# Last layer of a four-layer graph network: gates transposed in 64-row groups, squares taken from PSUM, gate copies per graph

**Profile.** The page is one execution under the profiler, slowest core; times in us unless marked ns, Lnnn a source line. Parts: engine busy times, 40 slices in busy tenths (PEclk is TensorE's granted clock), DMA queues, the critical chain, the costliest instruction groups (busy, mean ns, idle before and its releaser), DMA issues. The chain is left out here.

```text
span 2655.0 us, 92276 instructions
## 1 busy us (share of the span) xinstructions
PE 2611.6 (98%) x31532; PEld 2408.1 (91%) x31532; DVE 2088.3 (79%) x6042; ACT 2104.8 (79%) x7621; POOL 1035.2 (39%) x1549
## 2 busy tenths in 40 slices
PE   8999999999999999999999999999999999999997
PEld 8999999999999999999999999888888888888886
DVE  6877778787777777777777777687878878788786
ACT  6777777777777777777777777788888888888886
POOL 3454454544454444554444545312122121222212
PEclk9999999999999999999999999999999999999998
DMA  2222222222222222122222122211121211212121
GB/s 82 67 63 63 67 59 67 61 67 76 67 59 67 63 63 67 59 83 65 63 63 67 59 67 63 68 47 54 57 62 49 62 53 58 59 52 62 49 62 40
DMA packets 231552, 164.70 MB, mean 62 GB/s; under 512 B 79328, under 2 KB 231520, under 8 KB 231520
## 3 DMA queue, kind: packets, MB, share of 16 engines
q1 hardware_dynamic: 231520, 164.31, 21.0%
HBM read 97.14 MB, written 67.11 MB: 62 GB/s over the span
## 5 line engine op out<-in xcount | busy, mean ns | idle before, releaser
L823 ACT ACTIVATE probs_all<-probs_all,neg_max 128x128 f32<-128x128 f32 x1536 | 596.0, 389 | 13.3 <-DVE neg_max L1021 2.1
L380 POOL TENSOR_TENSOR probs_all<-probs_all,rcp 128x512 f32<-128x512 f32 x192 | 200.0, 1041 | 701.3 <-DVE rcp L1027 701.3
L910 ACT ACTIVATE probs_all<-psum,neg_max 128x128 f32<-128x128 f32 x1024 | 365.8, 388 | 29.8 <-DVE neg_max L1134 29.8
L404 POOL TENSOR_SCALAR x_new<-y_sum,neg_mean,rstd 128x256 f32<-128x256 f32 x512 | 285.1, 564 | 137.3 <-ACT rstd L846 126.8
L1035 DVE COPY probs_t_all<-psum 128x512 f32<-128x512 f32 x192 | 132.8, 692 | 257.8 <-PE psum L518 257.7
L486 PE MATMUL psum<-xt_hi,w_hi 128*128 128x256 f32 x1536 | 327.9, 295 | 2.1 <-DVE xt_lo L1006 2.1
L837 ACT ACTIVATE ot_hi<-psum 128x512 fp32r<-128x512 f32 x192 | 115.0, 599 | 263.7 <-PE psum L580 263.7
L486 PE MATMUL psum<-xt_lo,w_hi 128*128 128x256 f32 x1536 | 309.9, 283 | 0.0
L486 PE MATMUL psum<-xt_hi,w_lo 128*128 128x256 f32 x1536 | 307.1, 281 | 0.0
L1144 DVE SCALAR_TENSOR_TENSOR probs_all<-psum,probs_all 128x128 f32<-128x128 f32 x1024 | 251.2, 288 | 62.6 <-ACT probs_all L910 56.8
L823 ACT ACTIVATION_READ_ACCUMULATOR probs_all<-probs_all,neg_max 128x1 f32 x1536 | 287.6, 187 | 0.0
(11 more groups left out here) (113 smaller groups left out, 7258.9 us busy)
## 6 DMA issues: line engine op xcount, KB each, us to landing
x_mid<-x_new SPq DMA_DIRECT2D x192, 256.0 KB, 2.1
stage<-x_mid SPq DMA_DIRECT2D x192, 256.0 KB, 2.7
stage<-in_x SPq DMA_DIRECT2D x64, 256.0 KB, 2.7
x_keep<-x_mid SPq DMA_DIRECT2D x64, 256.0 KB, 3.0
out<-x_new SPq DMA_DIRECT2D x64, 256.0 KB, 2.1
mask_words<-in_adj SPq DMA_DIRECT2D x256, 32.0 KB, 2.3
raw_w<-in_attn_w SPq DMA_DIRECT2D x2, 1024.0 KB, 6.2
raw_w<-in_attn_w SPq DMA_DIRECT2D x2, 512.0 KB, 4.1
```

Source lines behind the costliest of these rows:

```text
L380: pool.tensor_tensor(probs[s][:, 0], probs[s][:, 0], rcp[s][:, 0:H].unsqueeze(2).to_broadcast([P, H, N]), ALU.mult).then_inc(probs_ready[0 ...
L404: last = pool.tensor_scalar(x_new[s][:, b * D:(b + 1) * D], y_sum[s][:, b * D:(b + 1) * D], neg_mean[s][:, b:b + 1], rstd[s][:, b:b + 1], ...
L823: last = act.activation(probs[s][:, b, h, :], probs[s][:, b, h, :], ACT.Exp, bias=neg_max[s][:, b * H + h:b * H + h + 1], accum_out=row_su ...
L910: last = act.activation(probs[s][:, p, i, :], psum[s][:, 2 * p + q, b * N:(b + 1) * N], ACT.Exp, bias=neg_max[s][:, p * 4 + i:p * 4 + i + ...
```

**Starting point.**

- time, median of 3 (lowest to highest): 2656.08 us (2655.41 to 2660.46)
- the profiled execution: its own time, its span: 2656.79 us, 2655.0 us
- busy over the span: TensorE, VectorE, ScalarE, GpSimd: 98%, 79%, 79%, 39%
- from 1700 to 2600 us, in the last layer: TensorE, VectorE, ScalarE, GpSimd: 884.40, 717.59, 763.29, 190.39 us of 900
- granted TensorE clock there: 1.00
- start of the row transposes of x of two half-iterations that follow each other: 2162.90 and 2177.33 us

**Reference program.**

```python
m = embs @ map_w.T + map_b
sem = m.reshape(b, s, h, dk).transpose(0, 2, 1, 3)
norm = jnp.maximum(jnp.linalg.norm(sem, axis=-1, keepdims=True), COS_EPS)
n = sem / norm
cos = jnp.einsum('bhsd,bhtd->bhst', n, n)
cos_adj = (cos * (~sm) > THRESHOLD)
q = (m @ q_w.T + q_b) ...; k = (m @ k_w.T + k_b) ...      # heads
scores = jnp.einsum('bhsd,bhtd->bhst', q, k) / jnp.sqrt(dk)
scores = jnp.where(sm, NEG, scores)
p_attn = jax.nn.softmax(scores, axis=-1) * keep
adj = cos_adj * p_attn
Ax = jnp.einsum('hbst,hbtd->hbsd', adj_h, sem_h)
out = relu((Ax @ gcn_W.T) / (adj_h.sum(-1, keepdims=True) + 1.0))
x = layernorm(x + out)
```

**Change tried.** The gates of the first half are transposed as two 64-row groups into two banks, and copied by a pattern that puts the halves together; the gates of the second half stay whole, but `gt1` copies them graph by graph, in two pieces, in a new order of columns. The sums of squares are one matmul of 512 columns in place of two of 256. `m_square` reads the projection from PSUM with its bias, in two pieces, and stands before `m_out`. `graph_pairs` of the second half writes banks 2 and 3 first and waits for each copy only where its bank is written. Some steps trade places in the lists.

```diff
@@ TensorE: square_sums, graph_pairs
-                for c in range(DC):
-                    last = pe.matmul(psum[s][:, 2, c * GB * N:(c + 1) * GB * N], head_ones[:], square[s][:, c, :],
-                                     start=True, stop=True)
-                last.then_inc(ss_psum[s], 1)
+                pe.matmul(psum[s][:, 2, :], head_ones[:], flat["sq"][s], start=True, stop=True).then_inc(ss_psum[s], 1)
...
-                    for p in range(2):
-                        pe.wait_ge(gt_ready[p][s], t * 2 + FULL)
-                for r in range(4):
-                    if half == 0:
+                    emptied = (gt_ready[0][s], t * 2), (gt_ready[1][s], t * 3), None, None
+                for r in (range(4) if half == 0 else (2, 3, 0, 1)):
+                    if emptied[r] is not None:
                         pe.wait_ge(emptied[r][0], emptied[r][1] + FULL)
@@ TensorE: transpose_gates, gated_values
+                if half == 0:
+                    pe.sem_inc(probs_seen[s], 1)
+                    for i in range(4):
+                        last = [transpose_half(s, 0, p * 4 + i, probs[s][:, p, i, :], a) for a in range(2)]
+                    if p == 1:
+                        for a in range(2):
+                            last[a].then_inc(gt_psum[a][s], 1)
+                    return
                 for i in range(4):
-                    last = pe.transpose(psum[s][:, GT_BANK[half][p], i * N:(i + 1) * N], probs[s][:, p, i, :], ident[:])
+                    o = gate_column(half, p, i) * N
+                    last = pe.transpose(psum[s][:, GT_BANK[half][p], o:o + N], probs[s][:, p, i, :], ident[:])
                 last.then_inc(gt_psum[p][s], 1)
...
                 for b in range(GB):
+                    if half == 1 and b == 1:
+                        pe.wait_ge(gt_ready[1][s], t * 3 + 2 + FULL)
@@ TensorE: graph
+                    if now is not None:
+                        transpose_gates(now, s, 1, 0)
                     if nxt is not None:
                         if not (led and s == 0):
                             graph_transpose_x(nxt, s)
-                    if now is not None:
-                        transpose_gates(now, s, 1, 0)
@@ ScalarE: m_square, gt1
-                act.wait_ge(m_ready[s], t + FULL)
+                act.wait_ge(m_psum[s], t + FULL)
                 act.wait_ge(n_ready[s], t + FREED)
-                act.activation(flat["sq"][s], flat["m"][s], ACT.Square).then_inc(sq_ready[s], 1)
+                for c in range(DC):
+                    last = act.activation(square[s][:, c, :], psum[s][:, 3, c * GB * N:(c + 1) * GB * N], ACT.Square,
+                                          bias=cols[:, 0, c:c + 1])
+                last.then_inc(sq_ready[s], 1)
...
-                act.activation(gates_t[s][half][:, 1].rearrange("p r i -> p (r i)"), psum[s][:, GT_BANK[half][1], :], ACT.Copy) \
-                   .then_inc(gt_ready[1][s], 1)
+                if half == 0:
+                    act.activation(halves(probs_t_all[:, s, 0])[:, 1], psum[s][:, 1, :].rearrange("p (g i) -> p g i", i=HP),
+                                   ACT.Copy) \
+                       .then_inc(gt_ready[1][s], 1)
+                else:
+                    for b in range(GB):
+                        act.activation(gates_t[s][1][:, 1, b * 2:b * 2 + 2].rearrange("p r i -> p (r i)"),
+                                       psum[s][:, GT_BANK[1][1], b * 2 * N:(b + 1) * 2 * N], ACT.Copy) \
+                           .then_inc(gt_ready[1][s], 1)
@@ ScalarE: graph
+                    if summed is not None:
+                        rstd_of(ATTN_ITS + summed, other)
                     if nxt is not None:
                         if not (led and s == 0):
                             split_hi(ATTN_ITS + nxt, s, 1)
-                    if summed is not None:
-                        rstd_of(ATTN_ITS + summed, other)
...
                     if nxt is not None:
+                        m_square(nxt, s)
                         m_out(nxt, s)
-                        m_square(nxt, s)
                     if ending is not None:
                         gt1(ending, other, 0)
                     if nxt is not None:
+                        graph_k(nxt, s)
                         inverse_norms(nxt, s)
-                        graph_k(nxt, s)
@@ VectorE: graph (gt0 of the first half copies by halves as gt1 does)
+                    if now is not None:
+                        gt0(now, s, 0)
                     if summed is not None:
                         statistics(ATTN_ITS + summed, other)
...
+                    if now is not None:
+                        output_scale(now, s)
+                    if ending is not None:
                         gate(ending, other, 0, 0)
-                    if now is not None:
-                        output_scale(now, s)
-                    if ending is not None:
                         gate(ending, other, 0, 1)
                     if now is not None:
                         output_rows(now, s)
-                    if ending is not None:
-                        gt0(ending, other, 0)
```

More of the change, by code:

```diff
@@ L156, in build, with gate_column @@
         HP = P // 2
+        def gate_column(half, p, i):
+            return (i % GB) * 2 + i // GB if (half, p) == (1, 1) else i
         def halves(flat_ap):
@@ L690, in transpose_gates @@
                 pe.wait_ge(gate_ready[p][s], t * 2 + half + FULL)
+                if half == 0:
[6 more added lines that the diff above has]
+                    return
                 for i in range(4):
-                    last = pe.transpose(psum[s][:, GT_BANK[half][p], i * N:(i + 1) * N], probs[s][:, p, i, :], ident[:])
+                    o = gate_column(half, p, i) * N
+                    last = pe.transpose(psum[s][:, GT_BANK[half][p], o:o + N], probs[s][:, p, i, :], ident[:])
                 last.then_inc(gt_psum[p][s], 1)
             def gated_values(t, s, half):
-                for p in range(2):
-                    pe.wait_ge(gt_ready[p][s], t * 2 + half + FULL)
+                pe.wait_ge(gt_ready[0][s], t * 2 + half + FULL)
+                pe.wait_ge(gt_ready[1][s], t * 3 + half + FULL)
                 pe.wait_ge(v_ready[s], ATTN_ITS + t + FULL)
                 for b in range(GB):
+                    if half == 1 and b == 1:
+                        pe.wait_ge(gt_ready[1][s], t * 3 + 2 + FULL)
                     for r in range(4):
@@ L705, in gated_values @@
                         last = pe.matmul(psum[s][r * DK:(r + 1) * DK, 2, o:o + N], v_rows[s][:, v:v + DK],
-                                         gates_t[s][half][:, p, q * GB + b, :], start=True, stop=True)
+                                         gates_t[s][half][:, p, gate_column(half, p, q * GB + b), :], start=True, stop=True)
                 if half == 1:
@@ L905, in graph_exps @@
                 else:
-                    act.wait_ge(gt_psum[p][s], t * 2 + half + FREED)
+                    for a in range(2):
+                        act.wait_ge(gt_psum[a][s], t * 2 + half + FREED)
                 for q in range(2):
@@ L1150, in gt0 @@
                 dve.wait_ge(gt_psum[0][s], t * 2 + half + FULL)
-                dve.tensor_copy(gates_t[s][half][:, 0].rearrange("p r i -> p (r i)"), psum[s][:, 0, :]) \
-                   .then_inc(gt_ready[0][s], 1)
+                if half == 0:
+                    dve.tensor_copy(halves(probs_t_all[:, s, 0])[:, 0], psum[s][:, 0, :].rearrange("p (g i) -> p g i", i=HP)) \
+                       .then_inc(gt_ready[0][s], 1)
+                else:
+                    dve.tensor_copy(gates_t[s][1][:, 0].rearrange("p r i -> p (r i)"), psum[s][:, 0, :]) \
+                       .then_inc(gt_ready[0][s], 1)
             def output_scale(t, s):
@@ L1198, in graph @@
                         graph_maxima(ending, other, 0, 1)
-                        gate(ending, other, 0, 0)
                     if now is not None:
@@ L1202, in graph @@
                     if ending is not None:
+                        gate(ending, other, 0, 0)
                         gate(ending, other, 0, 1)
```

**Effect.** The kernel now needs 0.68% less time.

The changed kernel takes 2637.98 us (median of 4; 2635.59 to 2639.69) against 2655.74 us before: ratio 0.9932, 95% interval 0.992 to 0.9945, 17.8 us less. Of the last layer's 64 half-iterations each is shorter by about 0.28 us, where 0.45 us was forecast.

A forecast was written before the change was run, and what follows sets the result against it. TensorE was taken to bound the last layer; 0.38 us from transposes, at most 0.05 from square sums and a mostly eaten copy gain made 0.45 us net, times 64 = 29 us less: 2628 us, range 2610 to 2648.

The forecast's parts named there:

- TensorE bounds the last layer: Last layer: TensorE's rows follow almost without a gap; a half-iteration takes about 14.4 us, 64 of them in the layer.
- Sixteen halves in place of eight whole transposes save 0.38 us: First half's gate transposes on TensorE, last layer: 0.66 us instead of 1.04, so 0.38 us less, 64 times: 24 us.
- ScalarE's longer list eats most of the gain of the copy per graph: ScalarE, last layer: splitting adds about 0.3 us (gate copy) and 0.27 (square), eating most of the copy's 0.1 to 0.2.
- The earlier square keeps the square sums from waiting: Last layer: square from PSUM ahead of the bias output keeps square sums from waiting once transposes end sooner; no separate size.
- The 512-column square sums save at most 0.05 us: TensorE's square sums, last layer: columns stay, one weight load is dropped from 1.03 us, gaining at most 0.05 us.
- The strongest way to the other side: Last layer: ScalarE's loop sets the period; net 0.19 us more each time, 12 us, 2668 us; slower by over 0.2%: 0.09.

**Why the prediction was right on the direction and too high on the size.**

**The main cause.** The forecast was 2628 us (2610 to 2648), 28 us less; 2637.98 us was measured, 17.8 us less. Most of it comes from two parts that the forecast had counted as nearly nothing or as a cost: ScalarE's gate copy per graph, and the square taken from PSUM ahead of the biased rows. With these two alone on the kernel before, it took 2643.4 us beside 2656.62 us, 13.2 us less. The half transposes, from which 24 us were expected, carry little: with whole transposes put back the changed kernel took 2639.35 us. So the direction was right, but that the time fell into the range is partly luck: the term that was to bring 24 of the 29 us brought 1 to 3, and gains that the sum held for small or did not hold made up for it.

**TensorE bounds the last layer: right.** What came off between blocks on TensorE came off the time. With the copy joined again the stretch of the gated values and the output transposes grew by 0.16 us, times 64 is 10 us; 9.5 us were measured. It is not the bound without exception: from 1750 to 2550 us its weight loads wait 28 times for VectorE's gates, 8.6 us in all, 7.2 us in the kernel before.

**Sixteen halves in place of eight whole transposes save 0.38 us: wrong, the step that failed.** The price came from the attention layers, where the 64-row transposes stand beside other 64-row work: there the sixteen take 0.49 us up to the next block, 0.39 less than eight whole ones. In the last layer they stand between 128-row blocks. There the last projection pair in front takes 0.33 us instead of 0.24, the block 0.64 us instead of 0.88 for whole ones, and the square sums behind it 0.96 us instead of 0.86: 0.05 us is left, 3 us in 64 half-iterations by the trace and 1.4 us by the medians, which their intervals do not resolve. The weight loads fit this: before whole transposes and the square sums behind them they run 0.11 us ahead of the first matmul, and around the halves they start with it, which is close to the 0.09 and 0.10 us lost at the two borders. What makes the 0.15 us within the block (0.64 for 0.49) no run takes apart. With the same sixteen halves in two blocks instead of one, and so one more border on each side, the kernel took 2659.97 us, 22 us more: about 0.34 us for one more visit to 64-row work, nearly all that the block saves. The Trainium skill, page "TensorEngine Tiling (Array Packing)", section "Tiling Modes" under Key Properties, says that changing the tiling mode drains TensorE. The traces are in line with it, by the loads that no longer run ahead; the 0.34 us is this kernel's.

**ScalarE's longer list eats most of the gain of the copy per graph: wrong.** The forecast took 0.90 us for two 256-column pieces from biased outputs and set it against 0.60 to 0.63 us of one piece, both as durations, which overlap. From start to next start the two copies take 0.54 us and the one 0.50 us. Square and biased rows together hold ScalarE for 1.62 us in either order. So the list grew by 0.04 us, not by 0.57, and what came back of the copy's gain of 0.20 us is 0.04 us, at the output transposes. This error made the gain too small and hid part of the first one.

**The earlier square keeps the square sums from waiting: right, and worth more than it was given.** With only the copy per graph the kernel took 2650.68 us beside 2656.62 us, and in every other half-iteration the square sums waited for the square, 0.96 us behind the transposes instead of 0.87. With both it took 2643.4 us. With the old square put back into the changed kernel it took 2649.11 us, 11 us more, and the wait for the square shows as 0.17 us.

**The 512-column square sums save at most 0.05 us: right.** No saving is seen: with whole transposes ahead, two matmuls of 512 columns take 0.86 us to the masks, and four of 256, with the copy and the square alone on the kernel before, take no longer in every other half-iteration.

**The strongest way to the other side, that the loop of the gates through ScalarE sets the period and the kernel takes 2668 us: not seen.** ScalarE did set the pace where the old square was in the way, but its list grew too little for a slower kernel.

**What the forecast left out.** In the kernel before, the masks of the second half of the heads waited for ScalarE's copy of the first half's gates: their weights were loaded 0.11 us after it ended, and the square sums ahead of them took 0.95 us. With the copy per graph and the square alone they wait as well, and the square sums take 0.86 and 0.94 us by turns. In the changed kernel with whole transposes the masks' weights are loaded before that copy ends, and it is 0.86 us each time. That is 0.04 us on average, 3 us in 64, of the 4 us between these two runs (2643.4 and 2639.35 us). So the 0.28 us of a half-iteration are, by the starts in the traces, about 0.16 from the copy, 0.08 from the masks and 0.05 from the halves; the earlier square gains nothing by itself there, but without it the rest turns into a wait.

**What stays open.** That the masks came free by the new order of the banks is argued from the code and the loads; the order was not run alone, and neither were the traded places nor the earlier square. The two runs compared last had different runs of the kernel before beside them.

**What to carry to other kernels.**

Price a block by the start of the next block, in the neighbourhood where it will stand: a small tile that is cheap among its like can lose its gain at the two borders. Before a stretch of the bottleneck engine is made shorter, look what the next engine delivers just in time behind it (here the square, which before the change ended 0.26 us ahead of its use); unless that comes sooner as well, the gain turns into a wait. Splitting a copy so that its consumer can start early costs little where the pieces follow one another without a wait, which the start of the next instruction shows and the sum of durations does not.

**What was not expected of the hardware.**

Between 64-row and 128-row work TensorE's first weights are not loaded ahead of the matmul, and one visit of sixteen half transposes to a 128-row stretch loses about 0.34 us: 0.09 in front, 0.15 within (0.64 us, where the same sixteen take 0.49 in the attention layers of the kernel before, 1013.47 to 1013.96), 0.10 in the block behind.

The changed kernel's 32-row pair products behind the 128-row masks also start with their load (both at 2166.14 us). What that costs, and whether it could be had by grouping the 32-row and 64-row blocks, was not tried.
